# Mixture-of-experts stage: one other piece of work behind each up-projection, instead of ups and downs in pairs

**Profile.** The page is one execution under the profiler, slowest core; times in us unless marked ns, Lnnn a source line. Parts: engine busy times, 40 slices in busy tenths (PEclk is TensorE's granted clock), DMA queues, the critical chain, the costliest instruction groups (busy, mean ns, idle before and its releaser), DMA issues.

```text
span 1780.7 us, 56223 instructions
## 1 busy us (share of the span) xinstructions
PE 1591.1 (89%) x23504; PEld 914.1 (51%) x23504; DVE 1147.4 (64%) x2678; ACT 1058.5 (59%) x1953; POOL 519.2 (29%) x411
## 2 busy tenths in 40 slices
PE   4788889883699999999999999999999999999988
PEld 2233333222555575656556555755665575556545
DVE  5766666632467666767766776676667667666754
ACT  2688777872255655564655556555655656565654
POOL 1000000001242523432443435234324533342331
PEclk8899998997799999999999999999999999999999
DMA  3433332333466456545754564565456446645641
GB/s 87 137 110 108 110 106 100 106 101 118 124 176 201 129 152 211 158 142 151 222 147 119 171 209 121 158 214 161 127 170 216 131 124 203 195 114 158 205 120 33
DMA packets 235362, 260.26 MB, mean 146 GB/s; under 512 B 111976, under 2 KB 183272, under 8 KB 234984
## 3 DMA queue, kind: packets, MB, share of 16 engines
q1 hardware_dynamic: 231600, 256.14, 47.4%
q10 hardware_dynamic: 3512, 0.54, 0.2%
HBM read 130.52 MB, written 92.54 MB: 125 GB/s over the span
## 4 chain that ended last, share of the span: by engine, by line
PE 55%; ACT 10%; DVE 5%; issue 3%; POOL 1%; DMA 1%; SPq 0%; DVEq 0%; ACTq 0%; POOLq 0%
PE p_up L1475 15%; PE p_gap L1411 7%; PE p_gap L1388 6%; PE p_down L1454 6%; PE p_gap L1372 5%; PE p_gap L1429 4%; ACT hid L1199 4%; ACT pr L1188 3%; ACT L1199 3%; PE p_gap L1441 3%; PE p_gap L1486 2%; PE p_up L1388 2%; PE p_up L1429 2%; DVE pT L1278 1%; DVE std L1221 1%
## 5 line engine op out<-in xcount | busy, mean ns | idle before, releaser
L1199 ACT ACTIVATE hid<-p_up,cols 128x160 f32<-128x160 f32 (+31 forms) x512 | 330.6, 697 | 468.1 <-PE p_up L1475 467.3
L1164 POOL TENSOR_TENSOR pr<-xa,ker_mask 128x32 f32<-128x32 f32 (+31 forms) x256 | 332.4, 1315 | 495.1 <-DMA xa<-s_scratch 387.0
L378 ACT ACTIVATE e_hid<-p_hid,b1c 128x1024 f32<-128x1024 f32 x256 | 268.7, 1112 | 88.2 <-PE p_hid L662 87.5
L1188 ACT ACTIVATE pr<-pr,nmx 128x80 f32<-128x80 f32 (+31 forms) x512 | 256.3, 502 | 37.5 <-DVE nmx L1303 36.1
L1278 DVE COPY pT<-p_gap 128x512 f32<-128x512 f32 x298 | 201.0, 687 | 91.2 <-PE p_gap L1411 88.6
L1303 DVE CUSTOM_DVE_ANT_0 pr<-p_down,pr 128x80 f32<-128x80 f32 (+31 forms) x512 | 200.1, 428 | 78.7 <-PE p_down L1454 72.7
L1475 PE MATMUL p_up<-ker_rows,w_up 32*64 32x16 f32 (+31 forms) x4096 | 181.8, 408 | 38.3 <-ACT hid L1199 32.8
L1411 PE MATMUL p_gap<-a_ident,pr 128*128 128x128 f32 x1192 | 187.0, 287 | 9.2 <-ACT pr L1188 2.6
L1221 DVE TENSOR_SCALAR std<-p_gap 128x512 f32<-128x512 f32 (+1 forms) x242 | 145.0, 641 | 67.0 <-PE p_gap L1388 64.8
L1388 PE MATMUL p_gap<-kk,raw 64*128 64x512 f32 (+3 forms) x656 | 155.5, 503 | 24.6 <-POOL kk L1140 14.2
L1411 PEld LDWEIGHTS p_gap<-a_ident,pr 128*128 128x128 f32 x1192 | 131.8, 143 | 88.4 <-issue 38.0
(11 more groups left out here) (129 smaller groups left out, 1884.2 us busy)
## 6 DMA issues: line engine op xcount, KB each, us to landing
s_scratch<-std SPq DMA_DIRECT2D x112, 512.0 KB, 3.6
gs<-gT_scratch SPq DMA_DIRECT2D x128, 256.0 KB
rot<-raw_sin SPq DMA_DIRECT2D x256, 128.0 KB, 3.0
s_scratch<-std SPq DMA_DIRECT2D x64, 384.0 KB, 2.5
rsb<-r_scratch SPq DMA_DIRECT2D x128, 128.0 KB, 3.2
xa<-s_scratch SPq DMA_DIRECT2D x8, 512.0 KB, 5.2
xa<-s_scratch SPq DMA_DIRECT2D x8, 496.0 KB, 5.5
xa<-s_scratch SPq DMA_DIRECT2D x8, 480.0 KB, 5.6
```

Of the source, the lines that this page charges most:

```text
L378: nc.scalar.activation(hid[:, j % AB], p_hid[:, j % HB], ACT.Gelu, bias=b1c[:, ep:ep + 1])\
L1164: nc.gpsimd.tensor_tensor(pr[:, 2 * s:2 * s + 2, w], xa[:, s % RING, :, wx], ker_mask[:, :, wx], ALU.add)\
L1188: nc.scalar.activation(pr[:, t, keys(ib, t)], pr[:, t, keys(ib, t)], ACT.Exp, scale=-1.0, bias=nmx[:, t:t + 1], accum_out=sums[:, t:t + 1] ...
L1199: nc.scalar.activation(hid[:, t // 2 % 2, two, 0:n_keys], p_up[:, two, 0:n_keys], ACT.Gelu, bias=cols[:, 3:4]).then_inc(gelu_done, 1)
```

**Starting point.**

- median of 3 runs: 1781.38 us (1780.41 to 1785.11)
- profiled execution: 1782.46 us, span 1780.7 us
- TensorE (PE) busy: 1591.1 us (89%)
- VectorE (DVE) busy: 1147.4 us (64%)
- ScalarE (ACT) busy: 1058.5 us (59%)
- mean granted TensorE clock: 0.964 of full speed

**Reference program.**

```python
h = x @ Wm + bm                                   # x is the layer-normed input
t = h.reshape(bs * L_ * H, HD)                    # 8 slots of 16 per row
logits = t @ expert_emb
w = jax.nn.softmax(logits, axis=-1)
topw, topi = jax.lax.top_k(w, K)                  # K = 2 of E = 16
hmid = jax.nn.gelu(jnp.einsum('td,edi->tei', t, W1) + b1, approximate=False)
eo = jnp.einsum('tei,eio->teo', hmid, W2) + b2
sel = jnp.take_along_axis(eo, topi[:, :, None], axis=1)
comb = (sel * topw[:, :, None]).sum(axis=1)
return comb.reshape(bs, L_, d) @ Wo + bo
```

**Modification.** The order of TensorE's instructions within a group changes. Before it was up, up, down half 0, down half 1, up, up, and then everything else. Now it is up, early piece, up, down half 0, up, down half 1, up, late piece. The early piece is a merge, the projection or the next chunk's slots; the late piece is the other merge, a transpose, the heads or the logits. No other engine's program changes, and no matmul is added or removed.

```diff
--- before.py
+++ after.py
@@ -700,30 +700,35 @@
                                                start=True, stop=True)
                 last_mm.then_inc(y_psum, 1)
 
-            def beside(n, g):
+            def early_piece(n, g):
 
                 if n == 0:
                     if g == 0:
                         slots(0, 1)
                         project_heads(1, p_c[:])
+                elif g in (1, 2):
+                    merge_experts(n - 1, 2 * g - 2)
+                elif g == 3:
+                    project(n - 1)
+                if n + 1 < CHUNKS and g >= 4:
+                    slots(n + 1, g - 4)
+
+            def late_piece(n, g):
+
+                if n == 0:
+                    if g == 0:
                         slots(0, 2)
                     if g == 1:
                         slots(0, 3)
                         logits(1, p_c[:])
                 elif g in (1, 2):
-                    merge_experts(n - 1, 2 * g - 2)
                     merge_experts(n - 1, 2 * g - 1)
-                elif g == 3:
-                    project(n - 1)
-                if n + 1 < CHUNKS:
-                    if g >= 4:
-                        slots(n + 1, g - 4)
-                    if g == 4:
-                        if n:
-                            pe.wait_ge(xf_ready, n)
-                        else:
-                            pe.wait_ge(diff_ready, 2)
-                        transpose_gates(n + 1, p_c[:])
+                if n + 1 < CHUNKS and g == 4:
+                    if n:
+                        pe.wait_ge(xf_ready, n)
+                    else:
+                        pe.wait_ge(diff_ready, 2)
+                    transpose_gates(n + 1, p_c[:])
                 if n + 2 < CHUNKS:
                     if g == 5:
                         pe.wait_ge(gT_ready, n + 2)
@@ -735,17 +740,19 @@
 
             for n in range(CHUNKS):
                 for g in range(GROUPS_E):
+                    prev = (n, g - 1) if g else (n - 1, GROUPS_E - 1)
                     up(n, EU * g)
+                    early_piece(n, g)
                     up(n, EU * g + 1)
                     if n == 0 and g == 1:
                         transpose_gates(0, p_eo[:, 1, :])
                     if n or g:
-                        prev = (n, g - 1) if g else (n - 1, GROUPS_E - 1)
                         down(*prev, 0)
+                    up(n, EU * g + 2)
+                    if n or g:
                         down(*prev, 1)
-                    up(n, EU * g + 2)
                     up(n, EU * g + 3)
-                    beside(n, g)
+                    late_piece(n, g)
             down(CHUNKS - 1, GROUPS_E - 1, 0)
             down(CHUNKS - 1, GROUPS_E - 1, 1)
             for i in range(4):
```

**Predicted.** The prediction took ScalarE's GELUs to bound the experts stage, TensorE nearly as full. Middle chunks gaining 3 us and the last chunk 3.5 us, with attention unchanged, made 6.4 us less: 1775.0 us, range 1764 to 1787 us.

**After the run.** The kernel now needs 2.0% more time.

The changed kernel takes 1817.24 us (1816.25 to 1822.85, four runs) against 1783.24 us for the kernel before on the same chip: the ratio is 1.0198, 95% interval 1.0171 to 1.0226, so it is 34 us slower. The profiled execution took 1816.25 us.

The account below looks back on a forecast made before the run.

Parts of the forecast that it names:

- the GELUs set the floor of the stage: Experts stage: ScalarE's GELUs, 268.7 us of work, are the limit, TensorE nearly as full; ScalarE idles 88.2 us.
- ScalarE would be fed evenly in group 0: Group 0 of a middle chunk: one piece behind each up closes ScalarE's waits of 0.57 and about 0.3 us.
- only 0.3 us of waiting would be left before group 2: Before group 2, behind two merges: ScalarE's wait of 2.58 us (2.10 in another chunk) shrinks to perhaps 0.3 us.
- the waits for the multiply would end: Downs' waits for the multiply, 12.5 us in all or 1.6 us a chunk, should mostly go.
- lone ups and half downs cost TensorE more: Groups 2 to 7: 0.17 us more per pair of ups, 0.06 us per split down; 2.8 us lost.
- the early projection waits 1.1 us: Group 3, right after merge 3: the projection waits for a multiply and a copy on VectorE, estimated 1.1 us.
- the other dependences of an early place: Middle chunks: the listed losses included no wait of early pieces other than the projection's.
- the last chunk gains 3.5 us: Last chunk, without slots: groups 4 to 7 each gain 0.9 us as group 0 does, together 3.5 us.
- attention keeps its time: Attention, after the experts stage: unchanged.
- a sum of 4.3 us gained and 3.9 us lost per middle chunk: Six or seven middle chunks: net about 0.4 us faster in each, 3 us together.
- The strongest way to the slow side: TensorE limits groups 4 to 7, layout switches cost more, early projection stalls ups: about 1786.5 us; chance of slower 0.20.

**Why the prediction was wrong.**

Main cause of the 34 us: the change makes TensorE, nearly full in the middle of this stage, change its kind of matmul far more often, and each change of kind costs it time. In a burst of the same pieces with nothing to wait for, at full clock, up up down down took 2.52 us and up down up down 2.84 us, and over three mixes of pieces the price was 0.16 to 0.20 us a change. By the order of pieces, and counting as one kind those whose matmuls cover the same part of the array (half downs and merges, 128 rows x 32 columns; slots, projection, transposes, heads and logits, 128 x 128; ups, 64 x 128), a middle chunk had 30 such changes and now has 58. In four middle chunks the same matmuls kept TensorE busy 179.54 us in place of 161.62 us: 17.9 of the 27.6 us by which these chunks grew.

Not all of the 17.9 us are changes of kind, though 28 at 0.16 us are 4.5 us, and 17.9 / 4 is 4.5 us too; that the two agree is in part luck. The cleanest comparison holds both the clock and the idle time: with the slots split sooner by VectorE and the projection late again, which leaves the 58 changes, one chunk at a granted clock of 1.00 took 48.31 us, 42.33 of them busy, and a chunk of the kernel before at 1.00 took 45.04 us, 39.07 of them busy. So the changes of kind cost 3.3 us a chunk net, an estimated 13 us in four, and are still the largest part of the 27.6 us. What is left of the 17.9, some 5 us, goes by this estimate with the lower granted clock of the changed kernel (0.95 against 0.96 over the four chunks). That 3.3 us are less than 28 at 0.16 us fits what the old order already paid: in that chunk of it three pairs of ups and two pairs of half downs were broken by a wait. A broken pair of ups kept TensorE busy 0.92 us (0.67 unbroken), a broken pair of half downs 2.06 us (1.86), an estimated 1.1 us together.

The Trainium skill, "TensorEngine Tiling (Array Packing)", section "Key Properties", says that changing the tiling mode, and not merely the tile, drains TensorE. The traces agree as far as they can show it: with ups and downs in pairs and the early piece between them, a merge followed by a half down, both 128 x 32, passed on after 0.88 us (246.45 to 247.33), while in the changed kernel a merge followed by an up took 1.00 us (151.09 to 152.09). That the loss is a drain in the sense of that page, and not another cost of the change of layout, no run here separates.

Second cause: new waits, 9.7 us net in the same four chunks. Slots have one PSUM bank; placed behind the first up they come before VectorE has split the slot before them (10.0 us in four chunks, none before), the projection comes before the copy that it reads (4.5 us), the gate transposes wait 2.9 us longer for the gates, and the row transposes 1.1 us for the norm. Against that, waits for ScalarE fell by 5.8 us and those for the multiply by 3.4 us. Moving the split one unit sooner on VectorE alone brought the ratio from 1.0198 to 1.0104. In the four middle chunks that run gained 6.3 us, but only 2.5 us of it as idle time; 3.8 us are busy time of the same order of matmuls at a granted clock of 0.97 in place of 0.95. So what the early waits alone are worth in time is not separated from the clock by any run here.

Point by point:

- That the GELUs set the floor of the stage, with TensorE nearly as full: the wrong way round. In four middle chunks of the kernel before TensorE was busy 161.62 us and ScalarE 147.51 us.
- That ScalarE would be fed evenly in group 0: half right. Its 0.57 and about 0.3 us of waiting there became 0.47 us, where the forecast had none left.
- That only 0.3 us of waiting would be left before group 2, out of 2.1 to 2.6: wrong. In the trace 0.29 us before the last GELU of group 1 and 1.54 us before group 2 are left. The step took ScalarE for the limit there; TensorE, with two merges, two half downs and four lone ups, was it.
- That the waits for the multiply would end, 1.6 us a chunk: in the middle chunks they ended, but were only 0.85 us a chunk; the 12.5 us of the whole stage lie in its ends too, where 7.9 us stayed.
- That lone ups and half downs cost TensorE more, 0.46 us in each of six groups, 2.8 us a chunk: the mechanism was right and somewhat undersized. It applies in groups 0 and 1 as well and came to 3.3 us a chunk at full clock, and to 4.5 us together with the lower clock.
- That the early projection waits 1.1 us: right, 4.5 us in four chunks.
- The step that failed most is a term put at nothing, the other dependences of an early place: slots behind the split of the slot before, 2.5 us a chunk, the gates 0.7 us and the norm 0.3 us.
- That the last chunk gains 3.5 us, 0.9 us in each of four groups: half right. At full clock a group of ups and downs alone took 4.56 us in place of 5.01 us, so it gained 0.45 us. The last 18 GELUs did take 20.8 us in place of 25.3 us, but that near agreement is luck: the kernel before ran its last groups at a granted clock of 0.74. And from the last exponential on, a stretch with slots still in the last but one chunk, 4.3 us were lost.
- That attention keeps its time: right, 1363.4 and 1363.5 us.

So a sum of 4.3 us gained and 3.9 us lost per middle chunk stood for a real one of 2.3 us gained (1.45 from ScalarE's side, 0.85 from the multiply) and 9.1 us lost (3.3 in changes of kind, 1.2 with the clock, 4.6 in new waits). Of the 7.2 us between the two, 3.5 us are the waits put at nothing, 2.0 us the gains taken too high, and 1.7 us the layout changes with the clock. The largest cost of the change and the largest fault of the forecast are thus not the same step. The strongest way to the slow side had named TensorE's limit, the layout changes and the stall of the early projection, but priced them together at 1 us a chunk, where 6.9 us were measured.

Left open: why the granted clock stood lower in the changed kernel, and why splitting sooner moved the wait to the norm of the row transposes (7.2 us in four chunks) rather than ending it.

**What to carry to other kernels.**

Before spreading pieces over an engine, ask whether it has idle time at that place: the half downs alone, moved apart, cost 1.6 us in a full chunk at the same clock and gained 0.45 us in each group of the last chunk, where TensorE had time, for a ratio of 0.9994 over the kernel. Count how often the order changes the kind of matmul, price each change from two neighbouring rows of the trace, and multiply by all groups. Compare busy times only between stretches of the same granted clock: here 17.9 us of busy time were 13 us at full clock. And for every piece that moves forward, look up what it reads and which buffer it refills: the wait that never ended last in the old place can end last in the new one.

**What the runs showed of the hardware.**

On TensorE at full clock a piece costs by its neighbours. An up took 0.34 us as the first of a pair, 0.33 as the second and 0.43 alone; a slot matmul 0.96, 0.95 and 1.06; a half down 0.88, 0.97 and 1.00 (start to start, in the bursts). The cost does not need the fp32r ups: fp32 slots and fp32 half downs in turn took 4.11 us a round, in pairs 3.77 us. ScalarE shows something alike but smaller: a GELU on 128x1024 took 1.11 us when it stood alone, and a run of four took 4.13 us in the kernel before and 4.25 us in the changed one.
